# Loads of four stages issued from the blocks of the norms ahead of them

### What does this kernel compute?

```python
x = x + L0_xattn(layernorm(x), ctx, mask)      # 16 query heads, 4 key/value heads of 128, 257 context rows
x = x + L0_attn(layernorm(x))                  # RWKV-7 recurrence, 4 heads of 64
x = x + L0_ffn(layernorm(x))                   # 16 experts, 4 of them per token, and a shared one
x = x + L1_xattn(layernorm(x), ctx, ctx, mask) # linear attention with relu features
x = x + L1_attn(layernorm(x))                  # softmax self-attention
x = L1_ffn(layernorm(x) ...)                   # 16 experts, 2 per token, and shared ones

# the part of L0_xattn in which most of the change lies
q = rmsnorm((h @ Wq + bq).reshape(b, s, 16, 128), qn_w)
k = rmsnorm((ctx @ Wk + bk).reshape(b, 257, 4, 128), kn_w)
v = (ctx @ Wv + bv).reshape(b, 257, 4, 128)
out = softmax(q @ k.T * scale + mask) @ v      # each key/value head serves 4 query heads
return out @ Wo
```

### What does the change do?

`layernorm` takes three things more: `load`, a function that issues transfers on SyncE in the norm's block; `arrived`, semaphores on which the statistics of every fourth tile wait; and `fill`, work for GpSimd ahead of its own. The four stages other than the two expert stages now call their norm themselves, and hand it their loads. `x` is loaded in four transfers, and no engine waits for them before the first norm's block. In "xl" the two casts of the weights (`wkvh`, `wqh`) move from VectorE to ScalarE, the subtraction for `wql` is split in two, and these stand between the instructions for the last context row. The buffers `cx` move to the outer scope, and the first two contexts and the mask are issued in "xl"; in "xm" the loop on SyncE issues context n+2 in step n.

```diff
--- before.py
+++ after.py
-def layernorm(nc, tag, x_sb, xnT, ident, neg_half, add_to_x=False, xn=None):
+def layernorm(nc, tag, x_sb, xnT, ident, neg_half, add_to_x=False, xn=None, load=None, arrived=None, fill=None):
 
 
     HALF = NT // 2
@@ -119,12 +119,19 @@
         xn_ready = sc.sem("xn_ready")
         turned = sc.sem("turned")
         with nc.Block() as block:
+            if load:
+                @block.sync
+                def _(sp):
+                    load(sp)
+
             @block.vector
             def _(dve):
 
                 for h in range(2):
                     tiles = range(h * HALF, (h + 1) * HALF)
                     for t in tiles:
+                        if arrived and t % 4 == 0:
+                            dve.wait_ge(arrived[t // 4], 16)
                         dve.bn_stats(stats[:, t, :], x_sb[:, t, :]).then_inc(stats_done, 1)
                     for t in tiles:
                         dve.wait_ge(stats_done, t + 1)
@@ -142,6 +149,8 @@
 
             @block.gpsimd
             def _(pool):
+                if fill:
+                    fill(pool)
...
-def cross_attention(nc, x_sb, xnT, ident, neg_half, ctxT_dram, ctx_lastT, w, vw_dram):
+def cross_attention(nc, x_sb, xnT, ident, neg_half, ctxT_dram, ctx_lastT, w, vw_dram, norm):
...
+        cx = [osc.sb(f"cx{i}", [P, CH, SKM]) for i in range(2)]
+        cx_loaded = [osc.sem(f"cx_loaded{i}") for i in range(2)]
...
-            pt = sc.pb("pt", [P, BLK])
-            pk = sc.pb("pk", [P, BLK])
-            pv = sc.pb("pv", [P, BLK])
...
+            def load(sp):
+                sp.dma_start(clT[:, :, :], ctx_lastT).then_inc(cl_loaded, 16)
+                for dst, src in ((wkv[:, :, 0:KVW], w["Wk"].rearrange("(h p) n -> p h n", p=P)),
+                                 (wkv[:, :, KVW:2 * KVW], w["Wv"].rearrange("(h p) n -> p h n", p=P)),
+                                 (bk[:, :], w["bk"].rearrange("(o n) -> o n", o=1).to_broadcast([P, KVW])),
+                                 (kn[:, :], w["kn_w"].rearrange("(p o) -> p o", o=1)),
+                                 (qn[:, :], w["qn_w"].rearrange("(p o) -> p o", o=1))):
+                    sp.dma_start(dst, src).then_inc(kv_w_loaded, 16)
+                sp.dma_start(wq[:, :, :], w["Wq"].rearrange("(h p) n -> p h n", p=P)).then_inc(wq_loaded, 16)
+                for dst, src in ((bv[:, :], w["bvT"]),
+                                 (bq[:, :], w["bq"].rearrange("(o n) -> o n", o=1).to_broadcast([P, QH * HD])),
+                                 (wo[:, :, :], w["Wo"].rearrange("(h p) n -> p h n", p=P))):
+                    sp.dma_start(dst, src).then_inc(w_loaded, 16)
+
+            norm(load)
+            pt = sc.pb("pt", [P, BLK])
+            pk = sc.pb("pk", [P, BLK])
+            pv = sc.pb("pv", [P, BLK])
             with nc.Block() as block:
                 @block.sync
                 def _(sp):
-                    sp.dma_start(clT[:, :, :], ctx_lastT).then_inc(cl_loaded, 16)
...
+                    for k in range(2):
+                        sp.dma_start(cx[k][:, :, :], ctxT_dram[k:k + 1, :, :, :].rearrange("o p c t -> p (o c) t")).then_inc(cx_loaded[k], 16)
                     for i in range(GQ):
                         sp.dma_start(mask[i * SQ:(i + 1) * SQ, :], w["mask"][0, :, :]).then_inc(w_loaded, 16)
...
+                    def key_value_rest():
+                        dve.wait_ge(upper_ready, 1)
+                        dve.tensor_tensor(wkvl[:, :, :], wkv[:, :, :], wkvh.bitcast(F32)[:, :, :], ALU.subtract)
+
+                    def query_rest(c):
+                        dve.wait_ge(upper_ready, 2)
+                        dve.tensor_tensor(wql[:, c, :], wq[:, c, :], wqh.bitcast(F32)[:, c, :], ALU.subtract)
+
                     ch = Chain(dve, step)
+                    dve.wait_ge(kv_w_loaded, 5 * 16)
+                    key_value_rest()
                     dve.wait_ge(k_ready, 1)
-                    dve.wait_ge(kv_w_loaded, 5 * 16)
                     k3 = pk[0:B, :].rearrange("p (n c) -> p n c", n=NKV)
                     ch.link(dve.tensor_tensor(kb[:, :, :], k3, bk[0:B, :].rearrange("p (n c) -> p n c", n=NKV), ALU.add))
                     ch.link(dve.tensor_tensor(sq[:, :, :], kb[:, :, :], kb[:, :, :], ALU.mult))
                     ch.link(dve.tensor_reduce(ss[:, :], sq[:, :, :], AX.X, ALU.add))
                     dve.tensor_scalar(ss[:, :], ss[:, :], 1.0 / HD, RMS_EPS, ALU.mult, ALU.add).then_inc(ss_ready, 1)
+                    dve.wait_ge(wq_loaded, 16)
+                    query_rest(0)
                     dve.wait_ge(k_ready, 2)
                     dve.tensor_copy(vT_last[:, :, :], pv[:, 0:NKV * B].rearrange("p (n b) -> p n b", n=NKV))
                     dve.wait_ge(rs_ready, 1)
                     dve.tensor_tensor(kb[:, :, :], kb[:, :, :], ss[:, :].unsqueeze(2).to_broadcast([B, NKV, HD]), ALU.mult).then_inc(kn_ready, 1)
 
                     ch.link(dve.tensor_scalar(qn[:, :], qn[:, :], SCALE, None, ALU.mult))
+                    query_rest(1)
                     dve.wait_ge(kT_ready, 1)
                     dve.tensor_scalar(kT_last[:, :, :], pt[:, 0:NKV * B].rearrange("p (n b) -> p n b", n=NKV), kn[:, 0:1], None, ALU.mult)
 
-                    dve.tensor_copy(wkvh[:, :, :], wkv[:, :, :]).then_inc(upper_ready, 1)
-                    dve.wait_ge(wq_loaded, 16)
-                    dve.tensor_copy(wqh[:, :, :], wq[:, :, :]).then_inc(upper_ready, 1)
-                    dve.wait_ge(upper_ready, 1)
-                    dve.tensor_tensor(wkvl[:, :, :], wkv[:, :, :], wkvh.bitcast(F32)[:, :, :], ALU.subtract)
-                    dve.wait_ge(upper_ready, 2)
-                    dve.tensor_tensor(wql[:, :, :], wq[:, :, :], wqh.bitcast(F32)[:, :, :], ALU.subtract)
+                @block.scalar
+                def _(act):
+                    act.wait_ge(kv_w_loaded, 5 * 16)
+                    act.activation(wkvh[:, :, :], wkv[:, :, :], ACT.Copy).then_inc(upper_ready, 1)
+                    act.wait_ge(wq_loaded, 16)
+                    act.activation(wqh[:, :, :], wq[:, :, :], ACT.Copy).then_inc(upper_ready, 1)
...
-            cx = [sc.sb(f"cx{i}", [P, CH, SKM]) for i in range(2)]
...
-                    with sp.Fori(0, NG) as g:
+
+                    def group(g, more):
                         for i in range(SPG):
                             n = g * SPG + i
                             k = i % 2
-
-                            sp.wait_ge(cx_cut, n + 1)
-                            sp.dma_start(cx[k][:, :, :], ctxT_dram[bass.ds(n, 1), :, :, :].rearrange("o p c t -> p (o c) t")).then_inc(cx_loaded[k], 16)
+                            if more or i < SPG - 2:
+                                sp.wait_ge(cx_cut, n + 3)
+                                sp.dma_start(cx[k][:, :, :], ctxT_dram[bass.ds(n + 2, 1), :, :, :].rearrange("o p c t -> p (o c) t")).then_inc(cx_loaded[k], 16)
                         sp.wait_ge(zeroed, 2)
                         sp.wait_ge(vw_stored, 16 * GQ)
                         sp.wait_ge(wo_ready, g + 1)
                         for h in range(GQ):
                             src = vw_dram[h, bass.ds(g * SPG, SPG), :, :].rearrange("b j c -> (b j) c")
                             sp.dma_start(vwg[h * SQ:h * SQ + QH, :], src).then_inc(vwg_loaded, 16)
+
+                    with sp.Fori(0, NG - 1) as g:
+                        group(g, True)
+                    group(NG - 1, False)
...
-def rwkv(nc, x_sb, xnT, ident, w):
+def rwkv(nc, x_sb, xnT, ident, w, norm):
...
+        def load(sp):
+            sp.dma_start(prm[:, :, :], w["prm"].rearrange("(h p) n -> p h n", p=P)).then_inc(prm_loaded, 16)
+            for n, dst, src in (("k", W["Wk"][:, :, :], w["W_k"].rearrange("(h p) n -> p h n", p=P)),
+                                ("low", w1[:, :, :], w["w1"].rearrange("(h p) n -> p h n", p=P)),
+                                ("low", a1[:, :, :], w["a1"].rearrange("(h p) n -> p h n", p=P)),
+                                ("low", w2[:, :], w["w2"]), ("low", a2[:, :], w["a2"]),
+                                ("r", W["Wr"][:, :, :], w["W_r"].rearrange("(h p) n -> p h n", p=P)),
+                                ("gate", g1[:, :, :], w["g1"].rearrange("(h p) n -> p h n", p=P)), ("gate", g2[:, :], w["g2"]),
+                                ("v", W["Wv"][:, :, :], w["W_v"].rearrange("(h p) n -> p h n", p=P)),
+                                ("out", W["Wo"][:, :, :], w["W_o"].rearrange("(h p) n -> p h n", p=P))):
+                sp.dma_start(dst, src).then_inc(loaded[n], 16)
+
+        norm(load)
...
-            @block.sync
-            def _(sp):
-                sp.dma_start(prm[:, :, :], w["prm"].rearrange("(h p) n -> p h n", p=P)).then_inc(prm_loaded, 16)
-                for n, dst, src in (("k", W["Wk"][:, :, :], w["W_k"].rearrange("(h p) n -> p h n", p=P)),
...
-def linear_attention(nc, x_sb, xnT, ident, ctxT_dram, ctx_lastT, w, v_last):
```

(84 more changed lines are left out.)

9 lines of the change are left out of this document (removed).

### Where does the old version spend its time?

One profiled execution on the slowest core, in us unless ns is written; L12 is line 12 of the kernel. 1 busy time (PEld: TensorE's weight loads), 2 busy tenths in 40 slices (PEclk: granted clock), 3 DMA queues, 4 the chain that ended last, 5 costly groups with the idle time before them and its releaser, 6 DMA issues. The chain is left out here.

```text
span 2640.0 us, 61881 instructions
## 1 busy us (share of the span) xinstructions
PE 2220.4 (84%) x23706; PEld 1826.4 (69%) x23706; DVE 1535.9 (58%) x3219; ACT 1117.2 (42%) x2476; POOL 744.2 (28%) x713
## 2 busy tenths in 40 slices
PE   3899999999999998699972769935999997874795
PEld 2688888888888887466671647724999996562573
DVE  4577766767667775766656413354655655357534
ACT  1555655655565655355531023312444443242131
POOL 1122222222222221611121733312333332311542
PEclk7999999999999999889866989977999998996897
DMA  4100000000000000000009323342222221006234
GB/s 150 30 20 18 17 17 18 21 21 17 17 20 18 17 21 2 25 2 2 2 2 304 110 89 100 104 147 67 68 62 67 67 62 29 17 3 204 81 99 142
DMA packets 100338, 150.28 MB, mean 57 GB/s; under 512 B 16186, under 2 KB 68328, under 8 KB 97770
## 3 DMA queue, kind: packets, MB, share of 16 engines
q1 hardware_dynamic: 88746, 122.09, 16.0%
q0 software_dynamic: 10752, 25.25, 2.7%
q10 hardware_dynamic: 704, 1.05, 0.2%
HBM read 103.01 MB, written 49.47 MB: 58 GB/s over the span
## 5 line engine op out<-in xcount | busy, mean ns | idle before, releaser
L395 POOL TENSOR_TENSOR xm_cxl<-xm_cx,xm_cxh 128x512 fp32r<-128x512 f32 x64 | 81.6, 1276 | 656.1 <-ACT xm_cxh L567 656.1
L429 PE MATMUL xm_KA<-xa_wkvh,xm_cxh 128*128 128x512 f32 x512 | 212.1, 414 | 17.5 <-POOL xm_cxl L395 16.4
L628 ACT ACTIVATE xm_pr<-xm_sm,xm_neg 128x257 f32<-128x257 f32 x256 | 128.9, 505 | 217.3 <-DVE xm_neg L725 217.3
L429 PE MATMUL xm_KA<-xa_wkvh,xm_cxl 128*128 128x512 f32 x512 | 202.9, 396 | 0.0
L429 PE MATMUL xm_KA<-xa_wkvl,xm_cxh 128*128 128x512 f32 x512 | 202.6, 396 | 0.0
L2802 POOL TENSOR_TENSOR lm_cxl<-lm_cx,lm_cxh 128x512 fp32r<-128x512 f32 x64 | 82.6, 1290 | 254.9 <-DVE lm_cxh L3020 254.9
L764 DVE TENSOR_TENSOR xm_oT<-xm_S,xa_bv 128x512 f32<-128x512 f32 x64 | 44.2, 691 | 154.0 <-PE xm_S L539 154.0
L539 PE MATMUL xm_S<-xm_pT,xm_V 128*128 128x128 f32 x1024 | 128.8, 280 | 0.0
L390 POOL TENSOR_TENSOR xm_krs<-xm_kss,main_neg_half 128x8 f32<-128x8 f32 x64 | 104.7, 1636 | 80.3 <-DVE xm_kss L669 80.3
L429 PEld LDWEIGHTS xm_KA<-xa_wkvh,xm_cxh 128*128 128x128 f32 x512 | 97.0, 190 | 40.5 <-POOL xm_cxl L395 16.6
L539 PEld LDWEIGHTS xm_S<-xm_pT,xm_V 128*128 128x128 f32 x1024 | 120.9, 194 | 5.0 <-issue 4.0
(11 more groups left out here) (495 smaller groups left out, 6344.2 us busy)
## 6 DMA issues: line engine op xcount, KB each, us to landing
dram_f_rows<-r_blank SPq DMA_DIRECT2D x16, 1028.0 KB, 10.9
q_xg<-dram_f_rows SPq DMA_DIRECT2D x128, 128.5 KB, 2.1
xm_cx<-in_ctxT SPq DMA_DIRECT2D x64, 256.0 KB, 2.7
lm_cx<-in_ctxT SPq DMA_DIRECT2D x64, 256.0 KB, 3.2
lm_v<-dram_la_v_last SPq DMA_DIRECT2D x64, 136.0 KB, 3.3
r_w<-in_f_W SPq DMA_DIRECT2D x6, 1408.0 KB
q_back<-dram_f_outs SPq DMA_DIRECT2D x16, 512.0 KB, 4.4
q_back<-dram_f_outs SPq DMA_DIRECT2D x16, 256.0 KB, 3.8
```

Of the source, the lines that this page charges most:

```text
L395: pool.tensor_tensor(cxl[k][:, :, :], cx[k][:, :, :], cxh[k].bitcast(F32)[:, :, :], ALU.subtract).then_inc(cx_cut, 1)
L429: mm = pe.matmul(out, a, b, start=(i == 0), stop=(i == len(flat) - 1))
L628: act.activation(pr[:, j, :], sm[:, j, :], ACT.Exp, bias=neg[:, j:j + 1], accum_out=tot[:, j:j + 1]).then_inc(exp_out, 1)
```

### What were the times without the change?

| what | value |
|---|---|
| time, median of 3 (lowest to highest) | 2639.32 us (2633.37 to 2640.12) |
| profiled execution, its time | 2641.75 us |
| profiled execution, its span | 2640.0 us |
| PE busy | 2220.4 us (84%) |
| DVE busy | 1535.9 us (58%) |
| ACT busy | 1117.2 us (42%) |
| POOL busy | 744.2 us (28%) |
| transfer of `x`, 2048 KB, issued at 0.81 us | 8.3 us to landing |
| first norm: first statistics start, first normalized tile starts | 10.61 us, 17.34 us |
| transfer of a context, 256 KB (`xm_cx`) | 2.7 us to landing |
| transfer of `xa_wo`, 2048 KB, issued at 29.59 us | 16.5 us to landing |
| RWKV: DVE idle ahead of its first instruction, until `rwkv_prm` has landed | 3.70 us |
| RWKV: issue of `rwkv_prm`, first DVE instruction | 1072.73 us, 1074.57 us |
| "xl": VectorE's casts and subtractions of the weights | 42.18 to 52.13 us |
| linear attention: 27 transfers issued by SyncE | 1795.94 to 1809.08 us |
| the norm ahead of RWKV: first statistics start, last copy ends | 1058.89 us, 1072.12 us |
| ACT copy of 128x256, of 128x512 | 0.41 us, 0.60 us |

### Faster or slower?

The edit saved 1.6% of the run time.

| what | before | after |
|---|---|---|
| time, median of 4 (lowest to highest) | 2637.91 us (2633.37 to 2640.12) | 2596.50 us (2587.78 to 2600.72) |
| span of the profiled execution | 2640.0 us | 2596.1 us |
| ratio, 95% interval | | 0.9841 [0.9812, 0.9870] |

The change takes 41.4 us (1.6%) off the median and 43.9 us off the profiled span. In the page of the changed kernel the engines are as busy as before (PE 2216.1 us against 2220.4, DVE 1533.1 against 1535.9): nearly all that went was time in which they stood still.

A forecast was written before the change was run, and what follows sets the result against it. Long loops are bound by TensorE (84% busy) and stay; gains come at seams where transfers or a VectorE chain decide TensorE's start. 22.4 + 14.3 + 5.3 + 1.5 = 43.5 us, to 2596 us, 8 in 10 between 2586 and 2609.

The forecast's parts named there:

- The start of the kernel: Kernel start up to the first context product: 22.4 us less, from 5.3, 14.3 and 2.8 us.
- The estimate of 2 us for ScalarE's first cast: In "xl" with weights there at the start: about 2 us of ScalarE's first cast, part of 13 us left of 27.5.
- Linear attention: First issue to first product, 14.4 us of waiting for the last of 27 transfers: 14.3 us less.
- the last of 27 transfers: Linear attention's loads take 13 us to issue, as long as a norm, so the last lands about with its end.
- Self-attention: From issue to product, a 5.5 us wait for wv: 5.3 us less.
- RWKV: Wait of 1.8 us for parameters behind the issue: 1.5 us less, if GpSimd's masks don't decide.
- The way to a slower kernel: SyncE stalls, first norm's block waits for weights, "xm" loses 3 us in each of 16 groups: about 2655 us; slower 0.01.
- The 9.4 MB of this part: Start of the kernel: nine MB take about 30 us, just inside the new start of "xm" near 32 us.

### Why was the prediction right in its total, and where two of its steps were not?

The main cause: the seams, where one stage hands over to the next, stood waiting for transfers, and for a chain of work behind those, and the change starts both earlier. The kernel went from 2637.91 to 2596.50 us. With the loads of the three later stages (RWKV, linear attention, self-attention) put back in their own blocks it took 2619.27 us, so that about half of the gain lies there. With cross-attention's weights alone put back behind the norm, the first context product (with which cross-attention's main loop begins) came at 46.02 us and not at 34.97; the whole time, 2600.59 us, does not show all of these 11 us, as told below. In what follows a lead is by how much an instruction starts earlier than the same one in the kernel before, in one profiled execution of each.

- **The start of the kernel** was to give 22.4 us (5.3 for loading x in four pieces, 14.3 for the first block of cross-attention with its weights already there and its casts on ScalarE, 2.8 for a context that waits when the main block begins) and gave 23.06: the block began 5.77 us earlier (18.86 against 24.63 us), lasted 14.37 us less, and the context was there at once, for 2.92 us. Each part held alone: x in one transfer cost 5.81 us at the first context product, late weights 11.05 us, the casts on VectorE 4.5 us. The terms overlap, as the casts on ScalarE pay only while the weights are early. The estimate of 2 us for ScalarE's first cast came to 1.91 us. The Trainium skill, in "ScalarE: Activation LUTs", section "What ACT_TABLE_LOAD costs", puts an activation with immediate operands at 186 ns and 0.833 ns per element of a partition; an estimate from these figures is 1.89 us for 2048 and 3.60 us for 4096 elements, and the trace has 1.91 and 3.60 us.
- **Linear attention** was to give 14.3 us and gave 13.7 (lead 23.39 to 37.06 us). The forecast had the last of 27 transfers land about with the norm's end. It was issued at 1771.61 us, 0.57 us before the norm's last copy ended (1772.18 us), and TensorE, which waited for it, began at 1773.27 us, some 0.5 us behind the start of its block (estimated as 0.6 us behind that copy, as at the start of RWKV). The norm itself also took 0.3 us longer (13.86 against 13.58 us).
- **Self-attention** was to give 5.3 us and gave 8.5 (lead 36.29 to 44.75). The wait for the weights `wv` was 5.5 us of it. The missing term is TensorE's clock: 3.0 us, the eight query products at 3.67 us in place of 6.64. Before, the granted clock was 1.00 of 2.4 GHz from 2240 to 2242 us, at the end of the norm, and 0.50 (1.2 GHz) from 2245 to 2247 us and from 2249 to 2251 us, after TensorE had fallen idle; in the changed kernel it was 1.00 from 2205.85 us, where these products begin, on. With the late loads put back the same products took 5.25 us, and the clock rose from 0.50 to 1.00 in their midst. The forecast counted the wait and not the work behind it. The Trainium skill, in "TensorE: Matmul & The Clock Gate", section "What's actually happening", has the lower clock as the default and activity as what lifts it; by that rule a wait of TensorE costs its length and then slower products, and this trace agrees (6.79 us of idle, then 6.64 us for 3.67 us of work).
- **RWKV** waited 1.8 us for its parameters before, and 1.5 us were to be gained if the masks that GpSimd makes from the start of the block on did not decide when its later products can begin. They did decide. The step that failed is this term: the first product came 3.4 us sooner, and 3.0 us of that went into a longer wait for the masks (3.68 us against 0.77). What stayed is 0.4 us.
- **No harm in the loops.** The way to a slower kernel was to be that SyncE stalls behind x, and that the new order of the context loads upsets the main loop of cross-attention. SyncE did not stall: it issued the last big weight, `wo`, at 8.87 us. The 9.4 MB of this part were through by about 29 us (DMA share 0.93 from 23 to 29 us, 0.01 from 29 to 35), ahead of the main block, as forecast. The new order cost the 16 groups nothing: the lead was 23.06 us ahead of them and 23.10 behind.

The forecast sum of 43.5 us met the 43.9 us between the two spans in part by luck, because the misses cancel: self-attention gave 3.2 us more than forecast and the start 0.7, RWKV gave 1.1 and linear attention 0.6 us less, and some 1.7 us were given back elsewhere (0.15 at the start of the norm ahead of RWKV, 0.77 in linear attention, 0.85 behind self-attention's first key product). By the interval of the ratio, 0.981 to 0.987, the gain is only known to be 34 to 50 us; the comparison of single instructions in two traces is what makes the terms readable.

What the forecast did not know of is that RWKV, which the change does not touch inside, can come out 11 us shorter or longer, as much as a seam is worth. With cross-attention's weights late, or with VectorE held up for 12.5 us ahead of the main block, RWKV took 306.9 and 306.8 us at a mean granted clock of 0.87, where it took 317.9 in the changed kernel and 316.0 before, at 0.84; so the first of these took back, in RWKV, the 11 us that it had lost at the start. What sets this is not shown: the start of RWKV differs in these runs, but starts 5.6 us apart gave the same length in four others, and executions of the unaltered changed kernel differ by 12.9 us among themselves. That the forecast was met rests on RWKV having nearly the same length in the two profiled executions (316.0 and 317.9 us), and that is luck too.

### What carries over to other kernels?

Where one stage hands over to the next, list for each engine what its first instruction waits for; loads that depend on nothing belong under the work of the stage ahead, and they pay until another wait (here the one for GpSimd's masks, and SyncE's 13 us of issues) ends last. Count a wait of TensorE together with the products behind it, since they may run at half the clock. Judge such a change by the lead of single instructions between two traces, stage by stage: whole times also carry what the clock does in a stage that was not touched, here up to 11 us. Even so, allow about 1 us: in one run, the lead at the start came out 1.1 us smaller for no edit of its own, as a piece of x arrived later.

### What did the runs show of the hardware?

- In RWKV identical work took 307 or 316 to 318 us, with the mean granted clock 0.87 or 0.84. The stage began at 1061.3 and 1064.3 us in the two short cases and at 1050.0 to 1055.6 and 1074.6 us in the six others. Whether the start sets it is not settled; in the piece of 20 us that lies about 124 us behind the stage's start the clock was 1.00 with 12.5 us of delay, 0.69 in the changed kernel and 0.91 in the kernel before, though the last two are both long. The Trainium skill, in "TensorE: Matmul & The Clock Gate", section "What's actually happening", says that the number of slow products at a kernel's start differs between runs of the same kernel, with where the clock gate stands when it starts. In kind, these runs agree, for the kernel as a whole: executions of the changed kernel took 2587.78 us at a mean granted clock of 0.925 and 2600.72 us at 0.920. That this is the cause, no run here shows.
- With 20 transposes ahead of self-attention's wait, the clock still fell from 1.00 to 0.50 in the 3.16 us in which TensorE was idle behind them. The 6 to 7 us wait with late loads in self-attention was followed by eight products of 6.64 us in one kernel and 5.25 us in another.
- SyncE's issue of two context transfers took 10.97 us when they stood right behind 6 MB of weights, and 3.72 us when the last weight had been issued 10 us earlier.
- The eight query products of self-attention took 6.64 us at a granted clock of 0.50 at first, 3.67 us at 1.00, and 5.25 us where the clock rose from 0.50 to 1.00 in their midst.
